# R's and Z's input projections kept in two PSUM banks of their own, with a new order of projections, bias adds and loads in a two-phase GRU and mixture-of-experts kernel

## The diff under test

The projections of R and Z go into banks 6 and 7, each bank with both chunks in its halves, and stay there to the end of the sweeps; `in_full`, the second projection and its copies go. In the full sweeps ScalarE and VectorE refill R's and Z's banks from there and add the bias as they do so. H's remainder `in_low` is made once at the start by VectorE, from H's bank. The order of the first projections becomes Z0, H0, R0, H1, Z1, R1 (the digit is the chunk), with R1 issued after the first item's gates; three warm-up groups of 4 small matmuls go, and the first group of 8 moves ahead of the first recurrent matmul. The input weights come by one DMA in place of three, and the identity by ScalarE's queue in place of SyncE's; with that x's second half and then the recurrent weights follow x's first half directly. The 16-bit copy of the recurrent weights is made in two pieces, and Z1's and H1's rounded copies move from ScalarE to VectorE. Left out of the diff: semaphores, the fallback loop, which reads x and the weights directly, and the wait for the second projections ahead of the experts.

```diff
@@ -33,9 +33,7 @@
 ROUND_SLOT = SLOT + 3
 R, Z, H = range(3)
 GATES = 3
-IN_ORDER = (Z, H, R)
-AGAIN_ORDER = ((H, 0), (H, 1), (R, 0), (Z, 0), (R, 1), (Z, 1))
-AGAIN_SWEEP = 2
+IN_ORDER = ((Z, 0), (H, 0), (R, 0), (H, 1), (Z, 1), (R, 1))
 SHARED = 2
 PAIRS = 4
@@ -47,7 +45,7 @@
 TOLERANCE = 2.0 ** -16
-WARM_UP, WARM_FIRST, WARM_ITEM, WARM_TURN = 50, 8, 4, 10
+WARM_UP, WARM_FIRST, WARM_TURN = 50, 8, 10
 WARM_COLS = 64
 EPS = 1e-9
@@ -96,7 +94,6 @@
         cond_router = sb("cond_router", [P, B, E])
         table_out = sb("table_out", [P, 2])
-        in_full = sb("in_full", [P, GATES, N])
         in_high = sb("in_high", [P, GATES, N], F32R)
         in_low = sb("in_low", [P, N], F32R)
@@ -148,7 +145,8 @@
         banks = [ctx.enter_context(nc.psum_tensor(f"bank{n}", [P, 512], F32)) for n in range(8)]
         gate_bank = [[banks[gate * CHUNKS + c][:, 0:CN] for c in range(CHUNKS)] for gate in range(GATES)]
-        spare = banks[6]
+        kept = {R: banks[6], Z: banks[7]}
+        in_ps = [[kept[gate][:, c * CN:(c + 1) * CN] if gate in kept else gate_bank[gate][c] for c in range(CHUNKS)] for gate in range(GATES)]
         shared_ps = [[banks[0], banks[2]], [banks[3], banks[5]]]
         routed_ps = [[banks[4], banks[1]], [banks[4], banks[1]]]
...
@@ -246,15 +241,6 @@
         def r_of(item):
             return r_full if is_full(item) else r_round
-        def again(item):
-            n = item // B - AGAIN_SWEEP
-            return n if 0 <= n < len(AGAIN_ORDER) else None
-        def kept_as(gate, c):
-            return AGAIN_ORDER.index((gate, c)) + 1
         def if_unsettled(eng):
             eng.wait_ge(settled_known, 1)
@@ -270,7 +256,6 @@
         @block.sync
         def _(sp):
             sp.dma_start(tokens(x_sb, 0), tokens(x_t, 0)).then_inc(x_loaded[0], 16)
-            sp.dma_start(ident_bf[:, :], identity).then_inc(ident_loaded, 16)
             sp.dma_start(tokens(x_sb, 1), tokens(x_t, 1)).then_inc(x_loaded[1], 16)
             sp.dma_start(w_rec_sb[:, :], w_rec).then_inc(w_rec_loaded, 16)
             sp.wait_ge(w_rec_loaded, 16)
@@ -318,16 +303,22 @@
                     pe.matmul(bank[0:WARM_COLS, 0:WARM_COLS], one, one, start=True, stop=True)
-            keep_warm(spare, WARM_UP)
-            for c in range(CHUNKS):
-                pe.wait_ge(x_loaded[c], 16)
-                for gate in IN_ORDER:
-                    if c == 0:
-                        pe.wait_ge(w_in_loaded[gate], 16)
-                    pe.matmul(gate_bank[gate][c], w_in_sb[:, gate * P:(gate + 1) * P], tokens(x_sb, c),
-                              start=True, stop=True).then_inc(in_done, 1)
+            keep_warm(banks[0], WARM_UP)
+            def project(gate, c):
+                pe.matmul(in_ps[gate][c], w_in_sb[:, gate * P:(gate + 1) * P], tokens(x_sb, c), start=True, stop=True).then_inc(in_done, 1)
+            pe.wait_ge(x_loaded[0], 16)
+            pe.wait_ge(w_in_loaded, 16)
+            project(Z, 0)
+            project(H, 0)
+            project(R, 0)
+            pe.wait_ge(x_loaded[1], 16)
+            project(H, 1)
+            pe.wait_ge(z_high, 1)
+            project(Z, 1)
             def seeds_of_gates(item):
@@ -342,7 +333,7 @@
                     c = chunk_of(item)
                     pe.wait_ge(r_high, c + 1)
-                    pe.wait_ge(zh_high_late if c else zh_high, 1)
+                    pe.wait_ge(z_high, c + 1)
                 seed(R, chunk_of(item))
                 seed(Z, chunk_of(item))
@@ -350,14 +341,13 @@
                 if item + B >= ITEMS:
                     return
-                if next_full(item):
-                    pe.wait_ge(low_done, CHUNKS)
                 if item >= B:
                     pe.wait_ge(cand_done, item + 1)
                 else:
-                    pe.wait_ge(zh_high_late if chunk_of(item) else zh_high, 2)
+                    pe.wait_ge(h_high, chunk_of(item) + 1)
+                    pe.wait_ge(h_low, chunk_of(item) + 1)
                 seed(H, chunk_of(item), next_full(item))
             def gate_of_item(gate, item):
@@ -376,38 +366,29 @@
                     pe.wait_ge(cand_done, item)
+                if item == B:
+                    pe.wait_ge(rounded, 3)
                 pe.wait_ge(reset_done, swept(item))
                 recur(H, item % B, by_row(row_tokens(reset_of(item), item % B)), is_full(item)).then_inc(h_pre, 1)
-            def project_again(item):
-                n = again(item)
-                if n is None or item % B >= CB:
-                    return
-                gate, c = AGAIN_ORDER[n]
-                half = item % B
-                if half == 0 and n >= 2:
-                    pe.wait_ge(in_kept, n - 1)
-                pe.matmul(again_ps[n % 2][:, half * T:(half + 1) * T], w_in_sb[:, gate * P:(gate + 1) * P],
-                          row_tokens(x_sb, c * CB + half), start=True, stop=True).then_inc(again_done, 1)
+            pe.wait_ge(rounded, 1)
+            seeds_of_gates(CB - 1)
+            keep_warm(banks[1], WARM_FIRST)
             pe.wait_ge(rounded, 2)
-            seeds_of_gates(CB - 1)
             for item in range(B, ITEMS + 1):
                 if item < ITEMS:
                     gate_of_item(R, item)
                     gate_of_item(Z, item)
-                if item < 2 * B:
-                    keep_warm(spare, WARM_FIRST if item == B else WARM_ITEM)
+                if item == B:
+                    pe.wait_ge(r_high, 1)
+                    project(R, 1)
                 if closes_chunk(item - 2) and item - 2 >= CB:
                     seeds_of_gates(item - 2)
                 if closes_chunk(item - 3):
                     seed_of_cand(item - 3)
                 if item > B:
                     cand_of_item(item - 1)
-                if item < ITEMS:
-                    project_again(item)
             def weights(col, width=P):
                 return moe_w[:, col:col + width]
...
@@ -532,13 +512,9 @@
         @block.scalar
         def _(act):
-            def load_w_in(gate):
-                act.dma_start(w_in_sb[:, gate * P:(gate + 1) * P], w_in[:, gate * P:(gate + 1) * P]).then_inc(w_in_loaded[gate], 16)
-            load_w_in(Z)
+            act.dma_start(w_in_sb[:, :], w_in).then_inc(w_in_loaded, 16)
             act.dma_start(small_sb[:, :], small).then_inc(small_loaded, 16)
-            load_w_in(H)
-            load_w_in(R)
+            act.dma_start(ident_bf[:, :], identity).then_inc(ident_loaded, 16)
             act.wait_ge(zeroed, 1)
@@ -547,28 +523,25 @@
             def bias_of(gate):
                 return bias_sum[:, gate:gate + 1]
-            def round_input(gate, c, done):
-                act.activation(tokens(in_high[:, gate, :], c), gate_bank[gate][c], ACT.Identity, bias=bias_of(gate)).then_inc(done, 1)
-            def keep_input(item):
-                n = again(item)
-                if n is None or item % B != CB:
-                    return
-                gate, c = AGAIN_ORDER[n]
-                act.wait_ge(again_done, CB * (n + 1))
-                act.activation(tokens(in_full[:, gate, :], c), again_ps[n % 2], ACT.Identity, bias=bias_of(gate)).then_inc(in_kept, 1)
+            def round_r(c):
+                act.wait_ge(in_done, in_order(R, c))
+                act.activation(tokens(in_high[:, R, :], c), in_ps[R][c], ACT.Identity, bias=bias_of(R)).then_inc(r_high, 1)
+            def first_z(c):
+                act.wait_ge(in_done, in_order(Z, c))
+                act.activation(rows(z_gate, c, 1, SLOT), by_row(in_ps[Z][c]), ACT.Sigmoid, bias=bias_of(Z)).then_inc(z_done, CB)
+            def first_cand(c):
+                act.wait_ge(in_done, in_order(H, c))
+                act.activation(tokens(cand, c), in_ps[H][c], ACT.Tanh, bias=bias_of(H)).then_inc(cand_done, CB)
             act.wait_ge(bias_ready, 1)
-            for c in range(CHUNKS):
-                act.wait_ge(in_done, in_order(c, 0))
-                act.activation(rows(z_gate, c, 1, SLOT), by_row(gate_bank[Z][c]), ACT.Sigmoid, bias=bias_of(Z)).then_inc(z_done, CB)
-                act.wait_ge(in_done, in_order(c, 1))
-                act.activation(tokens(cand, c), gate_bank[H][c], ACT.Tanh, bias=bias_of(H)).then_inc(cand_done, CB)
-                if c == 0:
-                    act.wait_ge(in_done, in_order(c, 2))
-                    round_input(R, 0, r_high)
+            first_z(0)
+            first_cand(0)
+            round_r(0)
+            first_cand(1)
+            first_z(1)
             def bank_of(gate, b, count):
                 return gate_bank[gate][b // CB][:, b % CB * T:(b % CB + count) * T]
@@ -588,8 +561,7 @@
                     act.wait_ge(r_done, swept(item))
                     c = chunk_of(item)
-                    act.wait_ge(in_kept, kept_as(R, c))
-                    act.activation(gate_bank[R][c], tokens(in_full[:, R, :], c), ACT.Copy).then_inc(r_seeded, 1)
```

(58 more changed lines are left out.)

## The computation

```python
Xz = einsum(X, Wxz) + bxz;  Xr = einsum(X, Wxr) + bxr;  Xh = einsum(X, Wxh) + bxh
def step(H, xs):
    xz, xr, xh = xs
    Z = sigmoid(xz + H @ Whz.T + bhz)
    R = sigmoid(xr + H @ Whr.T + bhr)
    H_tilda = tanh(xh + R * H @ Whh.T + bhh)
    H_new = Z * H + (1.0 - Z) * H_tilda
    Y = H_new @ Whq.T + bhq
    return (H_new, Y)
x = x + scan(step, h0, (Xz, Xr, Xh))       # h0 = cond
x = x + experts(x, cond)                   # shared + routed, over 3
```

## Where the time went without the edit

| stretch of core 6, us | what runs | PE busy | DVE busy | ACT busy |
|---|---|---|---|---|
| 8 to 10 | projections, sweep 0 | 2.00 | 1.29 | 1.18 |
| 10 to 12 | last projections, first seeds | 2.00 | 0.43 | 0.74 |
| 24 to 28 | round sweeps | 3.63 | 3.80 | 3.70 |
| 32 to 36 | last round sweep | 3.40 | 3.81 | 3.79 |
| 40 to 44 | full sweeps | 4.00 | 4.00 | 3.92 |
| 70 to 80.5 | rest of the experts, store | 7.71 | 5.72 | 1.54 |

### Its profile

The page is one execution under the profiler, slowest core; times in us unless marked ns, Lnnn a source line. Parts: engine busy times, 40 slices in busy tenths (PEclk is TensorE's granted clock), DMA queues, the critical chain, the costliest instruction groups (busy, mean ns, idle before and its releaser), DMA issues.

```text
span 80.5 us, 1833 instructions; the slowest of 8 cores (78.0 to 80.5 us)
## 1 busy us (share of the span) xinstructions
PE 71.5 (89%) x524; PEld 61.0 (76%) x524; DVE 60.9 (76%) x250; ACT 54.6 (68%) x211; POOL 7.2 (9%) x13
## 2 busy tenths in 40 slices
PE   6756999996968988979999999999989999999960
PEld 6725778675756776769999999999977888776830
DVE  0011616898898998999999999999996269988720
ACT  0620639797979899899999999999971279170000
POOL 1012001003110000000000000000000893000000
PEclk9999999999999999999999999999999999999999
DMA  0771390000000000000000000000000000000022
GB/s 0 191 137 33 88 389 27 0 0 12 4 0 0 0 0 8 0 0 0 0 4 0 8 0 0 0 4 0 0 4 8 0 0 0 0 0 0 0 69 73
DMA packets 1631, 2.14 MB, mean 27 GB/s; under 512 B 444, under 2 KB 1492, under 8 KB 1620
## 3 DMA queue, kind: packets, MB, share of 16 engines
q1 hardware_dynamic: 1044, 1.77, 7.2%
q10 hardware_dynamic: 576, 0.24, 1.2%
HBM read 1.74 MB, written 0.26 MB: 25 GB/s over the span
## 4 chain that ended last, share of the span: by engine, by line
PE 73%; ACT 10%; DMA 6%; issue 3%; DVE 3%; ACTq 1%; DVEq 0%
PE bank L298 42%; PE bank L416 9%; DMA w_in_sb<-w_in 6%; PE bank L329 6%; PE bank L473 5%; PE bank L392 4%; ACT in_full L561 3%; ACT r_round L577 3%; PE bank L467 3%; ACT cand L583 2%; ACT z_gate L580 2%; PE bank L318 2%; DVE reset_round L666 1%; PE bank L460 1%; PE bank L432 1%
## 5 line engine op out<-in xcount | busy, mean ns | idle before, releaser
L670 DVE SCALAR_TENSOR_TENSOR update<-z_gate,cand 128x128 f32<-128x128 f32 x60 | 17.5, 292 | 3.7 <-ACT cand L568 2.2
L298 PE MATMUL bank<-state_full,w_rec_sb 128*128 128x128 f32 x112 | 19.4, 295 | 0.4 <-ACT bank L592 0.3
L298 PE MATMUL bank<-in_high,ident_round 128*128 128x256 f32 x56 | 17.5, 354 | 0.0
L583 ACT ACTIVATE cand<-bank 128x128 f32<-128x128 f32 x56 | 15.6, 279 | 2.6 <-PE bank L298 2.1
L580 ACT ACTIVATE z_gate<-bank 128x128 f32<-128x128 f32 x56 | 15.9, 284 | 0.0
L298 PEld LDWEIGHTS bank<-state_full,w_rec_sb 128*128 128x128 f32 x112 | 15.1, 189 | 1.1 <-ACT bank L592 0.5
L674 DVE TENSOR_TENSOR_SCAN state_round<-z_gate,update 128x129 f16<-128x129 f32 x28 | 11.8, 423 | 0.1
L674 DVE TENSOR_TENSOR_SCAN state_full<-z_gate,update 128x129 f32<-128x129 f32 x28 | 11.9, 426 | 0.0
L298 PE MATMUL bank<-reset_full,w_rec_sb 128*128 128x128 f32 x56 | 10.9, 276 | 0.4 <-ACT cand L583 0.4
L298 PEld LDWEIGHTS bank<-in_high,ident_round 128*128 128x128 f32 x56 | 10.0, 196 | 0.4
L577 ACT ACTIVATE r_round<-bank 128x128 f16<-128x128 f32 x28 | 8.0, 287 | 1.6 <-PE bank L298 0.9
(11 more groups left out here) (83 smaller groups left out, 94.3 us busy)
## 6 DMA issues: line engine op xcount, KB each, us to landing
moe_w<-w_moe SPq DMA_DIRECT2D x1, 968.0 KB
x_sb<-x_t SPq DMA_DIRECT2D x2, 128.0 KB, 4.0
out_t<-out_sb SPq DMA_DIRECT2D x2, 128.0 KB, 2.6
w_in_sb<-w_in ACTq DMA_DIRECT2D x3, 64.0 KB, 5.0
w_rec_sb<-w_rec SPq DMA_DIRECT2D x1, 192.0 KB, 5.1
small_sb<-small ACTq DMA_DIRECT2D x1, 37.5 KB, 3.2
ident_bf<-identity SPq DMA_DIRECT2D x1, 32.0 KB, 3.0
sel_sb<-selectors SPq DMA_DIRECT2D x1, 24.0 KB
```

The costliest lines, as they stand in the source:

```text
L298: return pe.matmul(dst, lhs, rhs, start=start, stop=stop, skip_group_check=True)
L583: return act.activation(row_tokens(cand, b, count), bank_of(H, b, count), ACT.Tanh)
L670: return dve.scalar_tensor_tensor(out=update[:, b:b + count, 1:SLOT], in0=z_gate[:, b:b + count, 1:SLOT], scalar=1.0, in1=by_row(row_token ...
```

## Expected

It took TensorE's program to limit the start, a chain through the second projection's ScalarE copies and TensorE matmuls the round sweeps, and busy VectorE and TensorE the full sweeps: 82.1 - 1.0 - 1.7 + 0.8 = 80.2 us, range 78.9 to 81.6.

## Measured

Run time went down by 1.5%.

The kernel after takes 81.46 us (median; the kernel before in the same measurement 82.28 us). The ratio of after to before is 0.985, with a 95% interval of 0.981 to 0.989: 1.5% faster, 1.3 us. The profiled execution took 81.31 us; its slowest core, core 4, has a span of 79.5 us, the others 76.5 to 79.3 us.

The account below looks back on a forecast made before the run.

Parts of the forecast that it names:

- One weight transfer starts H0's projection earlier; 1.0 us gained before sweep 2.: Start: H0 starts before 6.74 us and R1 leaves the stretch; net of added costs, 1.0 us gained before sweep 2.
- VectorE's four added operations fall mostly where it idles.: Start: VectorE gets about four more operations of the 0.46 us kind, most of them while it idles.
- The round sweeps fall from 3.03 to 2.75 us, 1.7 us in six.: Round sweeps: without the second projection and its stored copies, each falls from 3.03 to 2.75 us; six save 1.7 us.
- The full sweeps lose 14 x 0.055 = 0.8 us in Z's refill.: Full sweeps: VectorE's Z refill, 0.41 us, becomes like the 0.46 us rounding; 14 refills lose 0.8 us.
- The way to slower: Whole kernel: chain-bound round sweeps, late transfer, refills losing 2.1 against 1 us gained; 83.2 us; slower by over 1%: 0.08.
- The 4.63 us that the prediction reads for five projections: Start: TensorE time read for five projections, 4.63 us, used to size R1's share.
- R1, which it counted at 0.9 us: Start: R1's projection leaves the opening stretch, freeing about 0.9 us of TensorE time.

## Afterwards

### Why the prediction was right in direction and range, and too large in size

A time of 80.2 us was predicted, within 78.9 to 81.6 us; the kernel took 81.46 us, 1.5% less than before where about 2.3% was forecast. That is inside the range by 0.14 us only. The main cause of the measured gain is the start: with the input weights in one transfer and x's second half and the recurrent weights right behind x's first half, sweep 0 ends at 11.2 us in place of 13.0 us (means of the cores), and the kernel before with this part of the change alone had a ratio of 0.986 (0.981 to 0.992), the same as the whole change with 0.985 (0.981 to 0.989). Taking the second projection out gave back 1.7 us in sweeps 2 to 7 in the mean of the cores, and that was spent again: 1.1 us in a longer sweep 1 and 0.8 us in longer refills. A lower TensorE clock behind sweep 1 had already taken its part of the 1.7 us.

- *One weight transfer starts H0's projection earlier; 1.0 us gained before sweep 2.* The sign was right, the parts were not. The start gained 1.8 us in the mean, 2.3 us from slowest core to slowest core, as the last matmuls that waited for input weights had started at 5.9 to 7.4 us and now start at 3.9 to 4.7 us. Sweep 1 then lost 1.1 us in the mean, 0.96 us on the slowest cores (3.01 to 3.97 us). What is left, 0.7 us in the mean and 1.4 us on the slowest cores, lies around the forecast because two misses partly cancel, which is luck.
- *VectorE's four added operations fall mostly where it idles.* This step failed. Z1's rounding stands ahead of the last scan of sweep 0 and H1's two operations ahead of the first scan of sweep 1, and TensorE waited 0.97 and 1.03 us for them. With the two operations that make H's remainder left out, sweep 1 was 0.57 us shorter. The rest was not taken apart. It is not the absence of the three small warm-up groups, since the kernel before without them has a sweep 1 of 2.67 us, shorter and not longer; against that the new sweep 1 is 1.3 us longer. VectorE did have an idle stretch of 0.56 us just before, while it waited for the first gate of sweep 1; no run tries Z1's rounding there.
- *The round sweeps fall from 3.03 to 2.75 us, 1.7 us in six.* The mechanism was right: the second projection held the sweeps back. A sweep takes 2.71 us where the clock is full, and the kernel before with only the second projection taken out has the same 2.71 us. The sum took 3.03 us for all six, but sweeps 2 and 3 had been at 3.43 us and sweep 7 at 3.80 us, so on a core with a full clock sweeps 2 to 7 took 17.63 us against 19.79 us, 2.2 us less. With only the second projection taken out they took 17.03 us; of the 0.6 us between the two, most lies in sweep 2 (3.27 against 2.7 us), and its cause was not looked into. On the slowest core of after they took 19.35 us, 0.4 us less. That the mean of the cores is 1.7 us less, as forecast, is luck too: the saving was larger, and the clock took some of it.
- *What the prediction left out: TensorE's clock.* It spoke of warm-up matmuls only as work that moves, and never asked what TensorE's activity would be in sweep 1. Around and behind the two waits the granted clock fell to 0.50 on six of eight cores, for up to 10 us, and a pair of seeds took 0.76 in place of 0.47 us. The round sweeps of the core that met the most of it took 1.7 us more than those of a core at full clock (19.35 against 17.63 us), and the time is that of the slowest core. With both waits filled by 26 small matmuls, the clock held on all cores and the ratio was 0.975 (0.967 to 0.983), the median 80.30 us. On the slowest core this is the largest part of what the sum missed.
- *The full sweeps lose 14 x 0.055 = 0.8 us in Z's refill.* Right: they went from 25.23 to 25.96 us. With the bias added once in place, and Z's refills plain copies from PSUM (0.41 in place of 0.47 us), they took 25.3 us; the same for R's refills on ScalarE left them at 25.97 us. So VectorE alone sets the pace there, though TensorE too was busy 4.00 of 4.00 us before.
- *The way to slower, with round sweeps bound by the latency of their chain, a late single transfer and refills that lose 2.1 us,* did not occur: the single transfer came earlier than the last of three, the round sweeps fell to 2.71 us and the refills lost 0.73 us.

On the slowest cores the account closes: 2.34 us gained up to the end of sweep 0, 0.96 lost in sweep 1, 0.44 gained in sweeps 2 to 7, 0.73 lost in the full sweeps, 0.09 lost in the rest, in sum 1.0 us between the spans of 80.5 and 79.5 us.

### What to carry to other kernels

Operations moved to an engine that is "idle on average" have to be placed against the one stage where they run; here sweeps 2 to 7 could have given 2.2 us, and about half of that came back in sweep 1, where another engine waited. Such waits cost twice when they leave TensorE with little to do, because its clock can fall afterwards, here for 3 to 10 us; look at the granted clock of each core by stretches, not at the slowest core's mean, and fill unavoidable waits with small matmuls in a bank that TensorE owns at that time. Where two engines both look fully busy, compare starts with starts: the one whose instructions follow each other without a gap at their smallest distance sets the pace, and only it pays for a longer instruction.

### What the hardware showed that was not expected

- The clock fell on six cores in or behind two TensorE waits of about 1 us each, with 0.7 us of matmuls between them; which cores, when and for how long changed from core to core in one execution (3 to 10 us at 0.50, and two cores not at all).
- Adding a bias of one value per partition cost 0.06 us in an operation on 128x256 on either engine: 469 against 407 ns on VectorE, 447 against 383 ns on ScalarE. The instruction's kind (VectorE) and the function (ScalarE, Identity and Copy) changed with it, so operand and kind are not told apart. The Trainium skill ("ScalarE: Activation LUTs", "What ACT_TABLE_LOAD costs") says that each per-partition pointer operand adds about 93 ns to an activation; this trace shows 64 ns.
- In the kernel after the first five projections took 4.61 us on cores 1 and 7 and 2.54 us on cores 5 and 6. The views print a granted clock of 1.00 for all four, but where the trace holds no clock event yet they print 1.00 too: the events begin at 9.7 and 10.0 us on cores 1 and 7, at 3.8 and 3.4 us on cores 5 and 6. In the order of these first events (cores 6, 5, 0, 2, 4, 3, 1, 7) sweep 0 ends at 9.8, 9.8, 10.4, 11.2, 11.8, 11.8, 12.3 and 12.3 us. The kernel before shows the same in the first pair of seeds, on core 7 at a recorded 0.50, on core 6 ahead of its first event (12.8 us), and on core 6 later at full clock:

```profile
9.56 0.99 PE L298 MATMUL bank<-in_high,ident_round 128*128 128x256 f32 x2
```

```profile
10.81 0.99 PE L298 MATMUL bank<-in_high,ident_round 128*128 128x256 f32 x2
```

```profile
16.57 0.47 PE L298 MATMUL bank<-in_high,ident_round 128*128 128x256 f32 x2
```

So the 1.00 given for core 6 between 8 and 12 us rests on no event; its matmuls took there what they take at 0.50. The 4.63 us that the prediction reads for five projections is such a slow stretch, and R1, which it counted at 0.9 us, takes 0.65 us as a group of two records where it runs in the kernel after. When the clock rises at the start goes with most of the spread between cores; what decides it was not looked into.
